# Down projection of a mixture-of-experts layer: four fp32 products per block of hidden units replaced by three fp32r products on split operands

## The chip, the cores and the metric

The kernel runs on one core of one Trainium2 chip. The metric is the time of one execution in device microseconds. The kernel before took 1434.62 us as the median of three runs (1431.06 to 1435.03).

A core has a matrix engine (TensorE, PE in the profile; PEld is its loading of stationary operands), a vector engine (VectorE, DVE), a scalar engine (ScalarE, ACT), GpSimd (POOL) and a queue engine (SyncE, SP) that here only issues DMAs. Each has its own instruction stream; they meet at semaphores.

## The reference

Four sublayers follow each other on x of 16 x 256 tokens of 128 values in fp32: attention, mixture of experts, attention, mixture of experts. Each computes `x = x + layernorm(f(layernorm(x)))`. Only the last one is touched by the change:

```python
shared = jax.nn.silu(xf @ Sg) * (xf @ Su) @ Sd
probs = jax.nn.softmax(xf @ Wr, axis=-1)
topk_p, topk_i = jax.lax.top_k(probs, K)                 # 2 of 16 experts
cw = zeros.at[arange(T)[:, None], topk_i].add(topk_p)
y = jax.nn.silu(xf @ wg) * (xf @ wu) @ wd                # of each expert
out = sum over experts of y * c[:, None]  +  shared
```

The shared expert has 128 hidden units, each of the 16 others has 64.

## The kernel before

**Stages.** Four functions, one for each sublayer, run one after the other; weights and x stay in SBUF. The last one, `second_ffn` (from L2262), is the stage of the change. It starts at about 1222 us of the span.

**Tiles and loops.** The 4096 tokens are cut into NT = 8 blocks of TOK = 512, a block into TT = 4 tiles of 128. The hidden units are cut into NQ = 9 groups of 128: q = 0 is the shared expert, q = 1 to 8 are pairs of routed experts. All experts are computed for all tokens, and the routing weight (0 for experts not chosen) is multiplied in. Each engine runs its own loop over steps k = 0 to 9, most of them in a hardware loop (`token_steps`). In step k the up projections are those of block k, the down projections those of block k - 1, and the result of block k - 2 is normalised and added to X. The order inside a step is written out by hand for each engine, and waits on semaphores tie the engines together.

**TensorE (L2360).** At the head of a step it does the last down projection (q = 8) of the block before last, then the router (L2410 to L2412, twelve small matmuls), then up(0), up(1), down(0), up(2), down(1) and so on to up(8), the transposes of the next block's normalised input zc (L2364), and down(7). Before down(5) it transposes the routing weights cw (L2428). `up` multiplies the transposed input with the gate and the up weights of group q. It does so in fp32r, with input and weights each split into a high half and a low half: hi x hi, hi x lo and lo x hi, three matmuls of 512 columns into each of two PSUM tiles (L2392 to L2394). `down` is one fp32 product per tile of 128 tokens (L2379), with the gated hidden values as the stationary operand and wd as the moving one:

```python
last = nc.tensor.matmul(ps_y[:, t * D:(t + 1) * D], src, a["wd"][:, q * D:(q + 1) * D], ...)
```

So y comes out in ps_y with tokens on the partitions. The profile shows a down projection as eight matmuls of 128 x 128.

**ScalarE (L2441).** For each q it computes silu of the gate product (L2458) into a ring of three tiles s. After silu(0) it copies ps_y into acc (L2462). After silu(1) it computes the router's Exp (L2465), with a table load ahead of it and one ahead of silu(2). Before silu(7) it copies the transposed gates gt. At the end of the step it casts the next block's transposed input to its high half xh (L2469).

**VectorE (L2471).** `hidden(q)` multiplies s with the up product from PSUM into h (L2551), for block k. `by_gate(q)` multiplies h of block k - 1 with the gate row spread over the partitions, gb, into p, a ring of two tiles (L2538). For each q from 1 on it does by_gate(q), then hidden(q); hidden(0) comes in q = 1 and waits for down(0) of the block before, which reads h[0]. Spread between these stand: the routing chain (maximum and shift of the logits before q = 1, softmax after hidden(2), first choice after hidden(3), second choice and cw ahead of hidden(4)), the statistics of y after hidden(1) (L2579), their aggregation after hidden(2) (L2584), normalising y after hidden(7) (L1642), and at the end of the step the input's low half xl (L2478).

**GpSimd (L2603).** One copy of the next block's input (zc, L2611); variance plus epsilon and its power -0.5 (ve, L2623, and rs, L2625) for y; the addition of normalised y to X (L2629).

**SyncE (L2334).** It writes gt to DRAM, reads it back spread over the partitions into gb, in four pairs of groups, and stores the finished rows of X.

Of the kernel before, what the change touches and what calls it, by code (L numbers as in the profile page):

```python
# [23 lines left out]
P = 128  # L24
# [18 lines left out]
def clip(n, top):  # L43

    return min(max(n, 0), top)
# [2216 lines left out]
def second_ffn(nc, X, Z, ident, a, out):  # L2262
# [5 lines left out]
    LAST = NT + 1  # L2268
    LINKS = 2 * BEST_LINKS + 6
# [4 lines left out]
    with ExitStack() as ctx:  # L2274
# [18 lines left out]
        p = sb("p", [P, 2, TOK])  # L2293
# [6 lines left out]
        acc = sb("acc", [P, TOK])  # L2300
# [12 lines left out]
        gates_out, p_ready = sem("gates_out"), sem("p_ready")  # L2313
        gates_in = [sem(f"gates_in{n}") for n in range((NQ - 1) // 2)]
# [15 lines left out]
        def gate_count(k, q):  # L2330

            return (NQ - 1) * clip(k - 1, NT) + q

# [27 lines left out]
        def _(pe):  # L2361
# [40 lines left out]
            for st in token_steps(pe, LAST, 2):  # L2402
# [12 lines left out]
                for q in range(1, NQ - 1):  # L2415
# [26 lines left out]
        def _(act):  # L2442
            act.wait_ge(last_full, TURNED)
            nc.scalar.copy(yT[:, :], ps_y[:, 0:S]).then_inc(turned_copied, 1)
            for st in token_steps(act, LAST, 3):
                k = st.k
                for q in range(NQ):
# [11 lines left out]
                    if q == 0 and live(k - 2):  # L2459
                        act.wait_ge(down_done, st.at(lambda k: NQ * (k - 1)))  # L2460
                        wait(act, x_new, st.at(lambda k: k - 2))
                        nc.scalar.copy(acc[:, :], ps_y[:, :]).then_inc(y_copied, 1)  # L2462
# [9 lines left out]
        def _(dve):  # L2472
# [53 lines left out]
            for st in token_steps(dve, LAST, 2):  # L2526
# [3 lines left out]
                def by_gate(q):  # L2530
# [6 lines left out]
                    wait(dve, down_done, st.at(lambda k: NQ * (k - 1) + q - 1 - (q == 1)))  # L2537
# [239 lines left out]
```

## Time and profile before

| | us |
|---|---|
| median of three runs | 1434.62 |
| profiled execution | 1432.57 |
| its span, first to last instruction | 1430.8 |
| TensorE busy | 1297.7 (91%) |
| VectorE busy | 1085.9 (76%) |
| ScalarE busy | 971.8 (68%) |
| GpSimd busy | 745.5 (52%) |

All numbers of the views come from the one profiled execution. Shares are of the span. Matmuls overlap each other: their durations are modelled ends, so the distance from start to start says what one costs. A row of the timeline gives start and duration of one instruction, or of several alike that follow each other (x8), and in brackets the idle time of the engine just before it with what ended it.

### The profile page before, as it was taken

What the parts mean: (1) busy time and instruction counts of PE and PEld (TensorE: products, weight loads), DVE (VectorE), ACT (ScalarE), POOL (GpSimd) and SP (SyncE); (2) the same over time, 40 slices, a digit from 0 to 9 for tenths busy, and PEclk for the clock granted to TensorE, in tenths of its full rate; (3) what the DMA queues carried; (4) which work ended last, traced back from release to release, by engine and by line L of the source; (5) the groups of instructions that cost most, each with busy time, mean ns of one, the idle gap of its engine ahead of it and who ended that gap; (6) DMA issues with size and microseconds to landing.
All of it is one profiled execution on the core that took longest, in us unless ns stands there. A gap on an engine that the chain in (4) does not pass through costs nothing. (4 is left out here: it accounts for less than half of the span.)

```text
span 1430.8 us, 34177 instructions
## 1 busy us (share of the span) xinstructions
PE 1297.7 (91%) x12121; PEld 987.2 (69%) x12121; DVE 1085.9 (76%) x3011; ACT 971.8 (68%) x1499; POOL 745.5 (52%) x981
## 2 busy tenths in 40 slices
PE   2899999999999788999828999999999998799997
PEld 2556666666665477899726777777777776688886
DVE  5578888888877679566567898889888776476766
ACT  1588888888888555888714777777777777344441
POOL 4676566688764357788585554555454330101112
PEclk9799999999999889999958999999999999899999
DMA  6010000011111012222122111111111110225253
GB/s 239 15 24 20 21 23 20 24 30 32 31 30 42 18 39 72 64 75 83 56 80 59 49 49 48 48 47 48 48 47 38 40 40 20 55 66 132 69 134 82
DMA packets 84429, 77.20 MB, mean 54 GB/s; under 512 B 18224, under 2 KB 72240, under 8 KB 83888
## 3 DMA queue, kind: packets, MB, share of 16 engines
q1 hardware_dynamic: 80176, 66.73, 17.5%
q0 software_dynamic: 4096, 8.40, 1.9%
q8 instruction: 95, 1.56, 0.5%
q14 instruction: 62, 0.51, 0.1%
HBM read 36.26 MB, written 13.63 MB: 35 GB/s over the span
## 5 line engine op out<-in xcount | busy, mean ns | idle before, releaser
L545 ACT ACTIVATE a_p<-a_ps_s 128x1024 f32<-128x1024 f32 x256 | 258.3, 1030 | 22.1 <-PE a_ps_s L404 21.6
L1318 DVE TENSOR_REDUCE a_qt<-a_ps_d 128x2 fp32r<-128x512 f32 x256 | 174.9, 690 | 43.0 <-PE a_ps_d L1097 37.2
L655 DVE TENSOR_REDUCE a_qt<-a_ps_d 128x2 fp32r<-128x512 f32 x256 | 174.7, 688 | 39.8 <-PE a_ps_d L415 38.0
L827 POOL TENSOR_TENSOR a_rn<-a_ss,a_half 128x16 f32<-128x16 f32 x56 | 162.7, 2921 | 1.3
L1219 ACT ACTIVATE a_pg<-a_ps_s 128x1024 f32<-128x1024 f32 x128 | 125.8, 1024 | 24.2 <-PE a_ps_s L1086 22.6
L422 PE MATMUL a_ps_o<-a_p,a_v 128*32 128x256 f32 x2048 | 128.3, 390 | 3.7 <-ACT a_p L545 3.7
L1097 PE MATMUL a_ps_d<-a_kpad,a_qs 128*128 128x512 f32 x256 | 126.3, 496 | 3.8 <-DVE a_qt L1318 1.5
L415 PE MATMUL a_ps_d<-a_kpad,a_qs 128*128 128x512 f32 x256 | 126.9, 496 | 1.9 <-DVE a_qt L655 1.4
L2458 ACT ACTIVATE f_s<-f_ps_g 128x512 f32<-128x512 f32 x72 | 43.1, 599 | 97.6 <-PE f_ps_g L2394 97.4
L1506 POOL DMA_INDIRECT a_picked<-ys,rows x64 | 67.3, 1051 | 61.5 <-PE a_ps_d L1097 50.5
L2179 DVE TENSOR_TENSOR f_sl<-f_s,f_sh 128x512 fp32r<-128x512 f32 x78 | 59.3, 798 | 51.5 <-ACT f_sh L1987 51.4
L422 PEld LDWEIGHTS a_ps_o<-a_p,a_v 128*32 128x32 f32 x2048 | 60.6, 111 | 52.5 <-issue 21.2
L1075 PE MATMUL a_ps_a<-ident,a_qt 128*128 128x128 f32 x512 | 77.4, 274 | 1.4 <-ACT a_kc L1237 0.8
L190 POOL DMA_INDIRECT xs<-Z,r_at x64 | 70.2, 1097 | 16.0 <-issue 15.2
L1241 ACT CAST a_qsm<-a_ps_a 128x512 fp32r<-128x512 f32 x64 | 37.6, 588 | 58.4 <-PE a_ps_a L1075 58.4
L415 PEld LDWEIGHTS a_ps_d<-a_kpad,a_qs 128*128 128x128 f32 x256 | 48.3, 189 | 37.5 <-issue 10.6
L2551 DVE TENSOR_TENSOR f_h<-f_s,f_ps_u 128x512 f32<-128x512 f32 x72 | 48.7, 686 | 33.1 <-PE f_ps_y L2379 19.1
L2379 PEld LDWEIGHTS f_ps_y<-wd,f_p 128*128 128x128 f32 x512 | 63.9, 191 | 9.1 <-DVE f_p L2538 6.0
L2379 PE MATMUL f_ps_y<-wd,f_p 128*128 128x128 f32 x512 | 67.3, 278 | 2.3 <-DVE f_p L2538 1.8
L1147 PE MATMUL a_ps_o<-a_pg,a_v 128*32 128x256 f32 x1024 | 68.5, 385 | 0.4 <-ACT a_pw L1245 0.4
L1097 PEld LDWEIGHTS a_ps_d<-a_kpad,a_qs 128*128 128x128 f32 x256 | 48.2, 190 | 29.3 <-issue 11.6
L1245 ACT ACTIVATE a_pw<-a_ps_s 128x1024 f32<-128x1024 f32 x64 | 65.9, 1030 | 0.1
(385 smaller groups left out, 3786.6 us busy)
## 6 DMA issues: line engine op xcount, KB each, us to landing
a_kpad<-a_kc SPq DMA_DIRECT2D x512, 32.0 KB
f_gb<-spread SPq DMA_DIRECT2D x64, 256.0 KB, 5.3
a_kpad<-a_kq SPq DMA_DIRECT2D x256, 32.0 KB, 1.8
f_xin<-xs SPq DMA_DIRECT2D x39, 128.0 KB, 2.1
ys<-f_yout SPq DMA_DIRECT2D x39, 128.0 KB, 2.1
w<-in_w SPq DMA_DIRECT2D x2, 2304.0 KB, 11.8
out_x<-X SPq DMA_DIRECT2D x8, 256.0 KB, 6.6
xs<-f_zero SPq DMA_DIRECT2D x15, 128.0 KB, 2.0
```

The costliest lines, as they stand in the source:

```text
L190: nc.gpsimd.indirect_dma_start(xs, bass.IndirectOffsetOnAxis(rt["at"][:, k, tile:tile + 1], 0), Z[:, tile * D:(tile + 1) * D], None).then_ ...
L415: nc.tensor.matmul(bank(st.k, f"m{part}")[:, :], qs2[:, (st.k - 1) % 2, t * P:(t + 1) * P], kpad[:, u % PAD_RING, 2 * c:2 * c + 2, :].rear ...
L422: last = nc.tensor.matmul(ps_o[SLOT * j:SLOT * (j + 1), half * S:(half + 1) * S], v32[:, u % V_RING, t, j, :], probs[:, u % 2, j, t, :], s ...
L545: nc.scalar.activation(probs[:, u % 2, 2 * c:2 * c + 2, :, :].rearrange("p a b c -> p (a b c)"), ps_s[:, 2 * c:2 * c + 2, :].rearrange("p ...
L655: nc.vector.tensor_reduce(qt2[:, (k - PEAK) % 4, 2 * part:2 * part + 2, SHIFT], bank(k, f"m{part}")[:, :].rearrange("p (a b) -> p a b", b= ...
L827: nc.gpsimd.tensor_tensor(rn[:, part * c:(part + 1) * c], ss[:, part * c:(part + 1) * c], half[:, 0:c], ALU.pow).then_inc(rn_ready, 1)
L1075: last = nc.tensor.transpose(ps_a[:, n:n + P], stacked(src[:, (u // NG) % 2, kind, t * H + t0:t * H + t0 + G, :]), ident[:, :])
L1097: nc.tensor.matmul(bank(k, f"m{part}")[:, :], qs[:, k % 2, t * P:(t + 1) * P], kpad[:, k % PAD_RING, GLOBAL, 2 * c:2 * c + 2, :].rearrange ...
L1147: nc.tensor.matmul(ps_o[SLOT * j:SLOT * (j + 1), 0:S], v32[:, u % V_RING, t, j, :], pg[:, u % 2, j, t, :], start=t == 0, stop=t == TPB - 1)
L1219: nc.scalar.activation(pg[:, u % 2, 2 * c:2 * c + 2, :, :].rearrange("p a b c -> p (a b c)"), ps_s[:, 2 * c:2 * c + 2, :].rearrange("p a b ...
L1318: nc.vector.tensor_reduce(qt[:, b % 2, GLOBAL, n:n + 2, SHIFT], bank(k, f"m{part}")[:, :].rearrange("p (j s) -> p j s", s=S), AX.X, ALU.ma ...
L2379: last = nc.tensor.matmul(ps_y[:, t * D:(t + 1) * D], src, a["wd"][:, q * D:(q + 1) * D], start=q == 0 and t == 0, stop=q == NQ - 1 and t ...
```

## The change

The down projection is turned round and split. `down(q)` becomes three fp32r matmuls of 512 columns, with wd's high or low half as the stationary operand and the split gated values as the moving one: wdh x ph, wdl x ph, wdh x pl. y then has the 128 features on the partitions and tokens along the free dimension. What follows from that:

- ScalarE makes the high half ph[q] of every p[q] by a cast to fp32r (`high`), after silu(q) in the same q, and that of h[0] in q = 4 (`high_first`).
- GpSimd makes every low half: pl = p - ph (`low`), nine a step. Order on GpSimd: zc, low(1) to low(4), the low half of h[0], low(5), ve and rs, low(6) to low(8), addition to X.
- p becomes a ring of four. VectorE computes by_gate(q + 1) ahead of hidden(q) (by_gate(1) and by_gate(2) before hidden(0)), and waits for the low half that read the ring's slot rather than for a down projection. hidden(0) waits for the low half of h[0] of the block before.
- ps_y is copied to yb rather than acc (ScalarE), and TensorE transposes yb back into a PSUM tile ps_b after down(1) (four transposes). Statistics and normalising read ps_b and stand later: statistics after hidden(3), ahead of the first choice; aggregation after hidden(4); normalising after hidden(8), ahead of xl.
- wd is split once, in step 0: ScalarE casts it to wdh after silu(2), VectorE makes wdl after hidden(8).

The core of the diff:

```diff
@@ TensorE @@
                         pe.wait_ge(last_step, LAST_Y)
+                        pe.wait_ge(last_step, WD_LO)
                     wait(pe, y_copied, st.at(lambda k: k - block))
-                else:
-                    pe.wait_ge(p_ready, st.at(lambda k: gate_count(k + 1 - block, q)))
-                for t in range(TT):
-                    src = h[:, 0, t * P:(t + 1) * P] if q == 0 else p[:, q % 2, t * P:(t + 1) * P]
-                    last = nc.tensor.matmul(ps_y[:, t * D:(t + 1) * D], src, a["wd"][:, q * D:(q + 1) * D],
-                                            start=q == 0 and t == 0, stop=q == NQ - 1 and t == TT - 1,
-                                            skip_group_check=True)
-                last.then_inc(down_done, 1)
+                pe.wait_ge(ph_ready, st.at(lambda k: half_count(k - block, q)))
+                hi, lo = [w[:, q * D:(q + 1) * D] for w in (wdh, wdl)]
+                nc.tensor.matmul(ps_y[:, :], hi, ph[:, half_at(q), :], start=q == 0, stop=False)
+                nc.tensor.matmul(ps_y[:, :], lo, ph[:, half_at(q), :], start=False, stop=False)
+                pe.wait_ge(pl_ready, st.at(lambda k: half_count(k - block, q)))
+                nc.tensor.matmul(ps_y[:, :], hi, pl[:, half_at(q), :], start=False, stop=q == NQ - 1
+                                 ).then_inc(down_done, 1)
...
+                    if live(k - 2) and q == TURN_BACK:
+                        pe.wait_ge(y_copied, st.at(lambda k: k - 1))
+                        wait(pe, y_normed, st.at(lambda k: k - 2))
+                        for t in range(TT):
+                            last = nc.tensor.transpose(ps_b[:, t * P:(t + 1) * P], yb[:, t * P:(t + 1) * P],
+                                                       ident[:, :])
+                        last.then_inc(y_turned, 1)
@@ ScalarE @@
+            def high(st, q):
+                act.wait_ge(p_ready, st.at(lambda k: gate_count(k, q)))
+                wait(act, down_done, st.at(lambda k: NQ * (k - 1) + q - 1 - (q <= HALVES)))
+                nc.scalar.copy(ph[:, half_at(q), :], p[:, q % P_RING, :]).then_inc(ph_ready, 1)
...
+                    if live(k - 1) and q > 0:
+                        high(st, q)
+                    if live(k) and q == FIRST_AT:
+                        high_first(st)
...
+                    if k == 0 and q == 2:
+                        nc.scalar.copy(wdh[:, :], a["wd"][:, :]).then_inc(turned_copied, 1)
@@ VectorE @@
-                    wait(dve, down_done, st.at(lambda k: NQ * (k - 1) + q - 1 - (q == 1)))
-                    nc.vector.tensor_tensor(p[:, q % 2, :], h[:, q, :], gb[:, q - 1, :], ALU.mult).then_inc(p_ready, 1)
+                    wait(dve, pl_ready, st.at(lambda k: half_count(k - 1, q - P_RING) if q > P_RING else
+                                              half_count(k - 2, q + P_RING) if k > 1 else 0))
+                    nc.vector.tensor_tensor(p[:, q % P_RING, :], h[:, q, :], gb[:, q - 1, :],
+                                            ALU.mult).then_inc(p_ready, 1)
...
                 for q in range(1, NQ):
-                    by_gate(q)
+                    for ahead in {1: (1, 2), NQ - 1: ()}.get(q, (q + 1,)):
+                        by_gate(ahead)
...
+                    if k == 0 and q == 8:
+                        dve.wait_ge(turned_copied, WD_HI)
+                        nc.vector.tensor_tensor(wdl[:, :], a["wd"][:, :], wdh[:, :].bitcast(F32), ALU.subtract
+                                                ).then_inc(last_step, 1)
-                    if q == 1 and live(k - 2):
-                        hold(dve, y_copied, st.at(lambda k: k - 1), passed)
+                    if q == 3 and live(k - 2):
+                        hold(dve, y_turned, st.at(lambda k: k - 1), passed)
                         for t in range(TT):
-                            last = nc.vector.bn_stats(bn[:, t, :], acc[:, t * D:(t + 1) * D])
+                            last = nc.vector.bn_stats(bn[:, t, :], ps_b[:, t * D:(t + 1) * D])
...
-                    if q == 7 and live(k - 2):
+                    if q == 8 and live(k - 2):
                         dve.wait_ge(rs_ready, st.at(lambda k: k - 1))
-                        normalise_tiles(nc, acc, mv, rs, acc).then_inc(y_normed, 1)
+                        wait(dve, x_new, st.at(lambda k: k - 2))
+                        normalise_tiles(nc, ps_b, mv, rs, acc).then_inc(y_normed, 1)
@@ GpSimd @@
+                def low(q):
+                    if not live(st.k - 1):
+                        return
+                    pool.wait_ge(ph_ready, st.at(lambda k: half_count(k - 1, q)))
+                    nc.gpsimd.tensor_tensor(pl[:, half_at(q), :], p[:, q % P_RING, :],
+                                            ph[:, half_at(q), :].bitcast(F32), ALU.subtract).then_inc(pl_ready, 1)
+                for q in range(1, FIRST_AT + 1):
+                    low(q)
+                if live(st.k):
+                    pool.wait_ge(ph_ready, st.at(lambda k: half_count(k, 0)))
+                    nc.gpsimd.tensor_tensor(pl[:, half_at(0), :], h[:, 0, :], ph[:, half_at(0), :].bitcast(F32),
+                                            ALU.subtract).then_inc(pl_ready, 1)
+                low(FIRST_AT + 1)
...
+                for q in range(FIRST_AT + 2, NQ):
+                    low(q)
```

`half_at(q)` is 2 for q = 0 and q % 2 otherwise, so ph and pl have two slots for the pairs and one for h[0]. `half_count(k, q)` is the number of halves that must be made when that of q of block k is.

## Rows read from the trace of the kernel before

**Rows 1.** The page's first part: busy time, share, instructions of each engine.

```profile
PE 1297.7 (91%) x12121; PEld 987.2 (69%) x12121; DVE 1085.9 (76%) x3011; ACT 971.8 (68%) x1499; POOL 745.5 (52%) x981
```

**Rows 2.** Busy time in a stretch: length, PE, PEld, DVE, ACT, POOL, clock, DMA.

```profile
1293.70:1317.50 23.80, 23.45 (x147) 20.31 (x146) 17.76 (x49) 9.85 (x15) 3.26 (x5) 1.00 0.42 98
```

**Rows 3.** Timeline (start, duration) of TensorE around one down projection.

```profile
1299.98 0.40 PE L2394 MATMUL f_ps_u<-xh,wl 128*128 128x512 f32 x1
1300.22 1.05 PE L2379 MATMUL f_ps_y<-wd,f_p 128*128 128x128 f32 x8
...
1301.34 0.39 PE L2393 MATMUL f_ps_g<-xl,wh 128*128 128x512 f32 x1
```

**Rows 4.** Timeline of one step, the instructions that the argument takes times from.

```profile
1293.69 0.28 PE L2410 MATMUL f_ps_t<-rwh,xh 128*128 128x16 f32 x1
...
1297.51 0.60 ACT L2458 ACTIVATE f_s<-f_ps_g 128x512 f32<-128x512 f32 x1 [0.32 <-PE f_ps_g L2394]
...
1299.18 1.28 DVE L2551 TENSOR_TENSOR f_h<-f_s,f_ps_u 128x512 f32<-128x512 f32 x2 [2.54 <-PE f_ps_y L2379]
...
1300.38 0.86 DVE L2579 BATCH_NORM_STATS2 f_bn<-f_acc 128x6 f32<-128x128 f32 x4
...
1301.07 0.60 ACT L2458 ACTIVATE f_s<-f_ps_g 128x512 f32<-128x512 f32 x1
...
1308.96 0.23 DVE L2570 TENSOR_TENSOR f_cw<-f_sel,f_ex 128x64 f32<-128x64 f32 x1
...
1309.69 0.60 PE L2428 MATMUL f_ps_t<-ident,f_cw 128*128 128x128 f32 x4
```

**Rows 5.** Timeline of the end of the step before that one.

```profile
1290.44 1.12 DVE L1642 TENSOR_SCALAR f_acc<-f_acc,f_mv,f_rs 128x128 f32<-128x128 f32 x4
...
1290.91 0.60 ACT L2458 ACTIVATE f_s<-f_ps_g 128x512 f32<-128x512 f32 x1 [1.69 <-PE f_ps_g L2394]
...
1291.40 0.60 PE L2364 MATMUL f_ps_t<-ident,f_zc 128*128 128x128 f32 x4
...
1291.82 1.47 POOL L2629 TENSOR_TENSOR X<-X,f_acc 128x512 f32 x1 [11.00 <-DVE f_acc L1642]
1291.84 1.95 PE L2379 MATMUL f_ps_y<-wd,f_p 128*128 128x128 f32 x16
...
1292.95 0.68 DVE L2478 TENSOR_TENSOR xl<-f_ps_t,xh 128x512 fp32r<-128x512 f32 x1
```

**Rows 6.** Timeline: the addition into X beside a gate product, and alone.

```profile
1409.38 0.68 DVE L2538 TENSOR_TENSOR f_p<-f_h,f_gb 128x512 f32<-128x512 f32 x1
...
1409.54 1.66 POOL L2629 TENSOR_TENSOR X<-X,f_acc 128x512 f32<-128x512 f32 x1 [10.11 <-DVE f_acc L1642]
...
1426.73 1.26 POOL L2629 TENSOR_TENSOR X<-X,f_acc 128x512 f32<-128x512 f32 x1 [1.23 <-DVE f_acc L1642]
```

**Rows 7.** Timeline in the second attention: a VectorE product begun inside a GpSimd subtraction.

```profile
788.62 0.73 POOL L1494 TENSOR_TENSOR a_kt<-a_proj,a_kt 128x256 fp32r<-128x256 f32 x1
788.91 0.53 DVE L1430 TENSOR_TENSOR heads<-bo 128x64 f32<-128x64 f32 x1
```

**Rows 8.** Groups by line: busy us, mean ns of one, idle before.

```profile
L1987 ACT CAST f_sh<-f_s 128x512 fp32r<-128x512 f32 x78 | 44.3, 620 | 0.0
...
L2625 POOL TENSOR_TENSOR f_rs<-f_ve,f_half 128x4 f32<-128x4 f32 x8 | 8.3, 1042 | 1.2 <-POOL f_ve L2623 0.9
...
L1624 DVE TENSOR_TENSOR f_sel<-f_key,f_first 128x64 f32<-128x64 f32 x16 | 3.6, 225 | 0.5
```

**Rows 9.** Timeline of the tail: first gate product, and copy of the last y.

```profile
1412.09 0.69 DVE L2538 TENSOR_TENSOR f_p<-f_h,f_gb 128x512 f32<-128x512 f32 x1 [1.30 <-DMA f_gb<-spread]
...
1422.16 0.59 ACT L2462 COPY f_acc<-f_ps_y 128x512 f32<-128x512 f32 x1 [9.86 <-PE f_ps_y L2379]
```

**Rows 10.** Timeline of TensorE at step 1's router, and a stretch behind it.

```profile
1245.53 0.28 PE L2410 MATMUL f_ps_t<-rwh,xh 128*128 128x16 f32 x1 [1.91 <-DVE xl L2478]
...
1248.40:1250.90 2.50, 2.50 (x7) 1.98 (x6) 0.01 (x1) 0.62 (x2) 0.00 (x0) 0.50 1.05 237
```

More of the change, by code:

```diff
@@ L2268, in second_ffn @@
     LAST = NT + 1
+    TURN_BACK = 2
+    P_RING, HALVES, FIRST_AT = 4, 2, 4
     LINKS = 2 * BEST_LINKS + 6
@@ L2292, in second_ffn @@
         h = sb("h", [P, NQ, TOK])
-        p = sb("p", [P, 2, TOK])
+        p = sb("p", [P, P_RING, TOK])
         lg, ex, key, sel1, sel2, far = [sb(n, [P, TT, E]) for n in ("lg", "ex", "key", "sel1", "sel2", "far")]
@@ L2299, in second_ffn @@
         half = sb("half", [P, TT])
-        acc = sb("acc", [P, TOK])
+        acc, yb = sb("acc", [P, TOK]), sb("yb", [P, TOK])
+        ph, pl = sb("ph", [P, HALVES + 1, TOK], F32R), sb("pl", [P, HALVES + 1, TOK], F32R)
+        wdh, wdl = sb("wdh", [P, NQ * D], F32R), sb("wdl", [P, NQ * D], F32R)
+        ps_b = pb("ps_b", [P, TOK])
         ps_g, ps_u = pb("ps_g", [P, 2, TOK]), pb("ps_u", [P, 3, TOK])
@@ L2313, in second_ffn @@
         gates_out, p_ready = sem("gates_out"), sem("p_ready")
+        ph_ready, pl_ready = sem("ph_ready"), sem("pl_ready")
+        y_turned = sem("y_turned")
+        WD_HI, WD_LO = 2, 9
         gates_in = [sem(f"gates_in{n}") for n in range((NQ - 1) // 2)]
@@ L2332, in gate_count, with half_at, half_count @@
             return (NQ - 1) * clip(k - 1, NT) + q
+        def half_at(q):
+            return HALVES if q == 0 else q % HALVES
+        def half_count(k, q):
+            if q == 0:
+                return 1 if k == 0 else NQ * (k - 1) + FIRST_AT + 2
+            return NQ * k + 1 + q + (q > FIRST_AT and live(k + 1))
         @block.sync
@@ L2444, in _, with high_first @@
             nc.scalar.copy(yT[:, :], ps_y[:, 0:S]).then_inc(turned_copied, 1)
+            def high(st, q):
+                act.wait_ge(p_ready, st.at(lambda k: gate_count(k, q)))
+                wait(act, down_done, st.at(lambda k: NQ * (k - 1) + q - 1 - (q <= HALVES)))
+                nc.scalar.copy(ph[:, half_at(q), :], p[:, q % P_RING, :]).then_inc(ph_ready, 1)
+            def high_first(st):
+                act.wait_ge(h_done, st.at(lambda k: NQ * k + 1))
+                wait(act, down_done, st.at(lambda k: NQ * (k - 1) + 1 if k > 0 else 0))
+                nc.scalar.copy(ph[:, half_at(0), :], h[:, 0, :]).then_inc(ph_ready, 1)
             for st in token_steps(act, LAST, 3):
@@ L2460, in _ @@
                         act.wait_ge(down_done, st.at(lambda k: NQ * (k - 1)))
-                        wait(act, x_new, st.at(lambda k: k - 2))
-                        nc.scalar.copy(acc[:, :], ps_y[:, :]).then_inc(y_copied, 1)
+                        wait(act, y_turned, st.at(lambda k: k - 2))
+                        nc.scalar.copy(yb[:, :], ps_y[:, :]).then_inc(y_copied, 1)
+                    if live(k - 1) and q > 0:
+                        high(st, q)
+                    if live(k) and q == FIRST_AT:
+                        high_first(st)
                     if q == 1 and live(k):
@@ L2575, in _ @@
                         last_batch(q)
-                    if q == 1 and live(k - 2):
-                        hold(dve, y_copied, st.at(lambda k: k - 1), passed)
+                    if k == 0 and q == 8:
[4 more added lines that the diff above has]
+                        hold(dve, y_turned, st.at(lambda k: k - 1), passed)
                         for t in range(TT):
-                            last = nc.vector.bn_stats(bn[:, t, :], acc[:, t * D:(t + 1) * D])
+                            last = nc.vector.bn_stats(bn[:, t, :], ps_b[:, t * D:(t + 1) * D])
                         last.then_inc(bn_done, 1)
-                    if q == 2 and live(k - 2):
+                    if q == 4 and live(k - 2):
                         hold(dve, bn_done, st.at(lambda k: k - 1), passed)
```

3 lines of the change are left out of this document (2 added, 1 removed).

## Prediction

> **What bounds the kernel now.** Read first the page's busy shares [rows 1]: TensorE has 91%, but that is a mean over stages, so the next view is the busy time of one step of the second feed-forward, the only stage that the diff touches [rows 2]. A full step, router to router, takes 23.8 us; TensorE is busy for 23.45 of them, VectorE for 17.76, ScalarE for 9.85, GpSimd for 3.26. So TensorE sets the step and GpSimd is nearly free. Then the timeline of that step, for the waits and for the room that the engines have.
>
> I count from the start of the step's router matmuls, 1293.69, as 0 [rows 4]. silu(1) starts at 3.82, then two table loads stand around Exp, and silu(2) starts at 7.38. VectorE's routing chain ends with cw at 15.50; TensorE transposes it at 16.00 without waiting, so the chain has 0.5 us of room. At the end of a step xl, VectorE's last work, ends at 1293.63 and the router starts 0.06 later [rows 5, 4]. So VectorE nearly binds at two places already.
>
> **TensorE's part.** A 512-column fp32r matmul takes 0.23 us (1299.98 to 1300.22 [rows 3]). With a down projection from 1300.22 on, the second matmul of the next up projection starts at 1301.34; with none it would be 0.23 behind. So a down projection costs 1.12 - 0.23 = 0.89 us. Three fp32r products of the same shape cost 3 x 0.23 = 0.70: 0.2 us less, 1.8 us in a step of nine. The four new transposes of yb cost what those of zc do, 1291.40 to 1291.84 = 0.44 [rows 5]. TensorE alone gives back 1.3 us per step.
>
> **What is added elsewhere.** ScalarE: nine copies to fp32r at 0.62 [rows 8] = 5.6 us per step; its load becomes 15.5 of 23.8. GpSimd: nine subtractions with two SBUF inputs. The nearest row is the addition into X of the same size: 1.26 when nothing else runs, 1.66 beside a gate product [rows 6]. I take 1.26, 11.3 us per step, and price the rest by itself below. Once, in step 0: the copy of wd, at most 1152/512 x 0.62 = 1.4 us on ScalarE, with room there, and its low half on VectorE, at most 1152/512 x 0.68 = 1.5, some 1.3 if 0.2 of an instruction is fixed. The latter stands ahead of xl, for which TensorE idles 1.9 us there already [rows 10]: +1.3. The statistics (0.86 [rows 4]; reading PSUM may add or save a tenth) move from q = 1, where VectorE sat behind Exp's table loads anyway, to q = 3, on the routing chain. Normalising (1.12 [rows 5]) moves from q = 7 to behind hidden(8), directly ahead of xl.
>
> **The chain behind each down projection.** A gate product (0.69), the copy (0.62), the subtraction (1.26), and 0.2 to GpSimd's start (1291.56 to 1291.82 [rows 5]) make 2.8 us; a pair of up and down takes 2.1. The ring of four and the gate one ahead cover that in the steady part. But ScalarE's copy stands behind silu, and there the cover ends three times. (a) High(1) precedes Exp, so silu(2) comes at 8.0; high(2) ends at 9.2, low(2) at 10.7. TensorE has up(3) and two of down(2)'s products done by 9.4: it waits 1.3 us. (b) low(6) stands on GpSimd behind the power for rs, 1.04 us [rows 8], and comes 0.8 late. (c) At the end, xl ended 2.7 us after silu(8) began (1290.91 to 1293.63 [rows 5]); now silu, hidden, normalising and xl follow each other, 0.60 + 0.69 + 1.12 + 0.68 = 3.1: 0.4 more. TensorE's work and these waits added up along the step make 25.1 us, 1.3 more than before, with no price yet on what VectorE and GpSimd do to each other.
>
> **That price.** Does a GpSimd instruction hold up VectorE? Inside this stage only GpSimd yields: the gate at 1409.38 takes its usual 0.68, and the add started under it takes 1.66 instead of 1.26, as if it had waited for the gate's end [rows 6]. But in the attention stage a VectorE product of 64 columns, both inputs in SBUF, started at 788.91 inside a GpSimd subtraction that ran from 788.62 to 789.35, and ended at 789.44: 0.53 us, against 0.225 for the like of it [rows 7, 8]. So whoever comes second waits for the other's end. An operation with an input in PSUM (hidden, xl, now the statistics) shows no such wait: xl took 0.68 beside the add of 1291.82 [rows 5].
>
> The Trainium skill's page "SBUF — State Buffer", section "Who interferes with whom", says it as a rule: VectorE with two SBUF inputs and GpSimd reading SBUF share an interface, it is held for a whole instruction, and the loser fully blocks. The trace agrees (the product ended 0.09 us after GpSimd). By the stage's own rows alone, VectorE never waiting, a step would be the 25.1 us above, and perhaps one more where GpSimd yields; by the rule it is what follows.
>
> Both must now go in turn: low halves 11.3, gates 8 x 0.69 = 5.5, eleven small two-input operations of the routing chain 2.5, the add 1.3, together over 20 us of each step, with dependencies between them. I follow a step on that basis. low(2) runs from 9.4 to 10.7, so the scaling of ex, ready at 9.7, ends at 10.8. low(3) takes over until 11.9, so gate(4), ready at 10.8, ends at 12.5. hidden(3) 13.2, statistics 14.0, first maximum 14.25. low(4), begun at 13.3, holds the comparison until 14.7; low(0) follows until 15.8 and holds the next product. The first choice ends at 16.4, gate(5) at 17.1; of the second choice one comparison stands behind low(5) until 19.3, and cw is ready at 19.8. Before, it was 15.5. TensorE has ended up(6) at 16.5 and waits 3.3 us for cw; the wait under (a) lies inside that. Then transposes to 20.3, down(5) 21.0, up(7) 22.4. hidden(4) and the aggregation come only after cw, so rs is ready at 22.9, low(6) at 24.2, down(6) ends at 24.45, up(8) at 25.85. As in (c): hidden(8) 26.9, normalised 28.0, xl 28.7. A step is 28.7 us, 4.9 more than 23.8.
>
> **The sum.** Steps 2 to 7: 6 x 4.9 = 29.4. Step 1 has the contention, but neither statistics nor normalising: +3.3. Step 0: +1.3. The tail: gates and low halves take turns with nothing else to fill the time, 0.69 + 1.26 - 0.1 = 1.85 us for each of eight, and the power comes once: 16 us from the first gate to the last product, where it was 1412.09 to 1422.1, 10.0, before [rows 9]. As the last low half and down come behind that, +7.4; the transposes of the last y and their handing over +0.8. Together 42 us. The profiled execution took 1432.57 (span 1430.8), so 1474; it lies 2 us under the median of the runs shown, which I leave to the range.
>
> **Rivals.** (1) VectorE is not held up: 7 x 1.3 + 1.3 + a tail at 1.26 apiece (+3) = 13, at 1446. For it: the gate of rows 6 wasn't stretched. Against: the rows of the attention stage; and a gate of this stage never met a long GpSimd operation that began first. (2) Faster: ScalarE and GpSimd stay ahead of TensorE everywhere, the statistics fit into the 2.5 us that hidden(0) waited for down(0) [rows 4] and no longer waits, and TensorE goes on setting the step: 7 x -1.3, step 0 hidden, tail even, about 1424. It decides at low(2), which must be there 9.4 us into the step, where I have 10.7, and at cw, at 16.5, where I have 19.8. Against: the two table loads ahead of silu(2) are in every step. (3) It doesn't do what it says, three products being no cheaper than 0.89: spoken against by the up projections of the same shape; and as TensorE would no longer set the step, it would hardly show. (4) Worse: the waits bring TensorE's clock down. After 1.9 us of idling and a router it was granted 0.50 from 1248.4 to 1250.9, the lower of its two levels [rows 10]. At half the clock an up projection behind cw would cost 6 x 0.23 = 1.4 more; the wait for low(6) hides most of that. Hidden nowhere it is 7 x 1.4, 1484, and with subtractions at 1.4 instead of 1.26 about 1494.
>
> **Chances and range.** The main course 0.62 (its own range 1458 to 1494); rival 1 with all between it and the main course 0.23; rival 2 0.07; beyond 1494 by rival 4 0.05; waits and gains that cancel 0.03. About 0.3% is what a measurement of this kernel can tell from no change. So faster 0.07, same 0.03, slower 0.90. The range, 1443 to 1494, takes in rival 1.
>
> **What would show it.** The three new products start 0.23 apart. The step, router to router, is 28.7 (25.1 in rival 1, 22.5 in rival 2). TensorE waits 3.3 us a step ahead of cw's transposes, released by VectorE. Gates and routing operations take up to 1.3 more than 0.69 and 0.22 where a subtraction began first; subtractions take 1.3 to 1.9. The third product of down(2) or down(6) waits for GpSimd. The prediction is wrong if the gates stay at 0.69 throughout, if cw is ready when up(6) ends, or if a step stays under 24.

## The result, and the profile after

The changed kernel takes 1484.32 us (median; 1479.55 to 1490.38), the kernel before 1432.72 (1430.17 to 1435.57): a ratio of 1.0364, with a 95% interval of 1.0342 to 1.0386. The forecast was 1474 us, slower, in a range of 1443 to 1494. The profiled execution has a span of 1481.5 us, 50.7 more than before.

First the whole page's shares, which answer to [rows 1]:

```profile
PE 1310.0 (88%) x11793; PEld 977.7 (66%) x11793; DVE 1131.9 (76%) x3012; ACT 1009.9 (68%) x1572; POOL 839.2 (57%) x1053
```

VectorE is busy 46.0 us longer, with only one instruction more. To see where the span's 50.7 us lie I divide both traces at the start of VectorE's copy of the logits, of which each step has one:

| stretch | before, us | after, us | more | forecast |
|---|---|---|---|---|
| start to first copy | 1225.25 | 1224.55 | -0.70 | 0 |
| step 0 | 21.82 | 24.67 | 2.85 | 1.3 |
| step 1 | 24.32 | 29.48 | 5.16 | 3.3 |
| steps 2 to 6 | 5 x 23.82 | 5 x 29.76 | 29.66 | 24.5 |
| step 7 and tail | 40.27 | 54.03 | 13.76 | 13.1 |

The busy times of such steps (1, 3, 4 and 6) answer to [rows 2]; the columns are length, PE, PEld, DVE, ACT, POOL, granted clock, share of the DMA engines, GB/s:

```profile
1249.22:1278.70 29.48, 25.79 (x102) 20.28 (x103) 20.64 (x37) 13.92 (x23) 12.40 (x10) 0.85 0.29 68
...
1308.49:1337.52 29.03, 24.55 (x106) 18.94 (x106) 23.07 (x50) 14.47 (x24) 14.78 (x13) 0.93 0.31 75
1337.52:1367.57 30.05, 25.50 (x106) 19.61 (x107) 23.16 (x50) 14.46 (x24) 14.80 (x13) 0.90 0.32 78
...
1397.86:1427.48 29.62, 24.29 (x106) 18.50 (x106) 22.93 (x49) 14.36 (x24) 14.62 (x12) 0.94 0.33 76
```

VectorE went from 17.76 to about 23.1 us in a step, and TensorE no longer runs at 1.00. Who is held up is seen in VectorE's timeline of the step that begins at 1337.52 (start, duration, instruction, idle before it):

```profile
1342.40 1.72 DVE L2583 TENSOR_TENSOR f_p<-f_h,f_gb 128x512 f32<-128x512 f32 x1
...
1346.79 0.85 DVE L2648 TENSOR_TENSOR f_ex<-f_ex,f_inv 128x64 f32<-128x64 f32 x1
1347.76 1.59 DVE L2583 TENSOR_TENSOR f_p<-f_h,f_gb 128x512 f32<-128x512 f32 x1
...
1351.56 1.22 DVE L1622 TENSOR_TENSOR f_key<-f_key,rev 128x64 f32<-128x64 f32 x1
...
1355.31 0.95 DVE L1624 TENSOR_TENSOR f_sel<-f_key,f_first 128x64 f32<-128x64 f32 x1
...
1356.56 0.22 DVE L2617 TENSOR_TENSOR f_cw<-f_sel,f_ex 128x64 f32<-128x64 f32 x1
```

and in GpSimd's of the same stretch:

```profile
1342.29 1.29 POOL L2679 TENSOR_TENSOR f_pl<-f_p,f_ph 128x512 fp32r<-128x512 f32 x1 [5.14 <-ACT f_ph L2475]
1346.27 2.53 POOL L2679 TENSOR_TENSOR f_pl<-f_p,f_ph 128x512 fp32r<-128x512 f32 x2 [2.70 <-ACT f_ph L2475]
1350.15 1.29 POOL L2679 TENSOR_TENSOR f_pl<-f_p,f_ph 128x512 fp32r<-128x512 f32 x1 [1.35 <-ACT f_ph L2475]
1351.41 1.30 POOL L2686 TENSOR_TENSOR f_pl<-f_h,f_ph 128x512 fp32r<-128x512 f32 x1
1354.92 1.26 POOL L2679 TENSOR_TENSOR f_pl<-f_p,f_ph 128x512 fp32r<-128x512 f32 x1 [2.21 <-ACT f_ph L2475]
```

The gate begun at 1342.40 falls into the subtraction of 1342.29 to 1343.58 and takes 1.72 instead of 0.69. The comparison at 1351.56, 0.22 by itself, ends 0.07 us behind the subtraction of 1351.41; the one at 1355.31 ends 0.08 behind that of 1354.92. VectorE is cw's maker, and cw is late. TensorE, same step:

```profile
1335.72 0.28 PE L2428 MATMUL f_ps_t<-rwh,xh 128*128 128x16 f32 x1 [0.36 <-DVE xl L2522]
...
1337.90 0.63 PE L2411 MATMUL f_ps_g<-xl,wh 128*128 128x512 f32 x1
1338.33 0.63 PE L2412 MATMUL f_ps_g<-xh,wl 128*128 128x512 f32 x1
...
1341.53 0.39 PE L2396 MATMUL f_ps_y<-f_ph,f_wdh 128*128 128x512 f32 x1
1341.76 0.40 PE L2397 MATMUL f_ps_y<-f_ph,f_wdl 128*128 128x512 f32 x1
1341.99 0.40 PE L2399 MATMUL f_ps_y<-f_pl,f_wdh 128*128 128x512 f32 x1
1342.23 0.39 PE L2410 MATMUL f_ps_g<-xh,wh 128*128 128x512 f32 x1
...
1356.91 0.77 PE L2446 MATMUL f_ps_t<-ident,f_cw 128*128 128x128 f32 x4 [3.28 <-DVE f_cw L2617]
...
1357.90 0.63 PE L2397 MATMUL f_ps_y<-f_ph,f_wdl 128*128 128x512 f32 x1
1358.33 0.63 PE L2399 MATMUL f_ps_y<-f_pl,f_wdh 128*128 128x512 f32 x1
...
1360.82 0.39 PE L2412 MATMUL f_ps_u<-xh,wl 128*128 128x512 f32 x1
```

A down projection costs three spacings of 0.23, and later 3.28 us are lost ahead of the transposes of cw. Matmuls stand 0.43 apart, the lower of the clock's two levels, at two places: at the head of the step, behind the router, until 1340.0, and behind the wait for cw until 1360.8. The tail's rows, which answer to [rows 9], show GpSimd with the power between its low halves:

```profile
1456.34 8.03 POOL L2679 TENSOR_TENSOR f_pl<-f_p,f_ph 128x512 fp32r<-128x512 f32 x5 [1.28 <-ACT f_ph L2475]
...
1465.09 1.33 POOL L2693 TENSOR_TENSOR f_rs<-f_ve,f_half 128x4 f32<-128x4 f32 x1
1466.39 2.50 POOL L2679 TENSOR_TENSOR f_pl<-f_p,f_ph 128x512 fp32r<-128x512 f32 x2
```

### The profile page after: what moved, and what is told of

It is laid out like the page before. It is cut to its first block and busy times, and to the rows that moved or that the text cites. A ratio compares the mean times of both kernels' runs of the same rounds, so it can differ in the third digit from the quotient of the medians.

```text
span 1481.5 us, 33825 instructions
## 1 busy us (share of the span) xinstructions
PE 1310.0 (88%) x11793; PEld 977.7 (66%) x11793; DVE 1131.9 (76%) x3012; ACT 1009.9 (68%) x1572; POOL 839.2 (57%) x1053
## 5 line engine op out<-in xcount | busy, mean ns | idle before, releaser
L545 ACT ACTIVATE a_p<-a_ps_s 128x1024 f32<-128x1024 f32 x256 | 258.3, 1030 | 21.7 <-PE a_ps_s L404 21.1
L2679 POOL TENSOR_TENSOR f_pl<-f_p,f_ph 128x512 fp32r<-128x512 f32 x64 | 84.6, 1330 | 94.9 <-ACT f_ph L2475 94.9
L2179 DVE TENSOR_TENSOR f_sl<-f_s,f_sh 128x512 fp32r<-128x512 f32 x78 | 59.1, 797 | 51.4 <-ACT f_sh L1987 51.3
L2475 ACT CAST f_ph<-f_p 128x512 fp32r<-128x512 f32 x64 | 39.4, 615 | 49.2 <-DVE f_p L2583 40.5
L2583 DVE TENSOR_TENSOR f_p<-f_h,f_gb 128x512 f32<-128x512 f32 x64 | 65.4, 1036 | 2.0 <-DMA f_gb<-spread 0.4
```

What stands on the lines that cost most here:

```text
L545: nc.scalar.activation(probs[:, u % 2, 2 * c:2 * c + 2, :, :].rearrange("p a b c -> p (a b c)"), ps_s[:, 2 * c:2 * c + 2, :].rearrange("p ...
L2679: nc.gpsimd.tensor_tensor(pl[:, half_at(q), :], p[:, q % P_RING, :], ph[:, half_at(q), :].bitcast(F32), ALU.subtract).then_inc(pl_ready, 1)
```

## The experiments

The theory: GpSimd's low halves and VectorE's operations with two operands in SBUF hold each other up; VectorE carries the routing chain, and TensorE waits for it. The rivals: the nine low halves cost by being late for the third product; or the gain is eaten elsewhere in the change (copies, normalising, transposes).

**1. No low halves.**

```diff
-                nc.tensor.matmul(ps_y[:, :], hi, pl[:, half_at(q), :], start=False, ...
+                nc.tensor.matmul(ps_y[:, :], hi, ph[:, half_at(q), :], start=False, ...
```

The nine subtractions are left out too, and those who waited for them wait for the high half.

> The changed kernel without GpSimd's nine low halves a step: the third product takes ph again (part of the result's precision is left out), waits on a low half become waits on the high half. Theory (VectorE and GpSimd hold each other up, and the low halves come late): gates and routing operations fall back to 0.69 and 0.22 us, cw is ready about 16.3 us into a step, TensorE no longer waits for it; a step is 23.3 to 24.3 us and the whole 1430 to 1442. Rival (ScalarE's copies, the transposes and the moved statistics cost most): a step stays above 26 us, 1455 or more.

Measured: 1435.84, ratio 1.0030 (1.0016 to 1.0043). So 48 of the 52 us hang on the low halves, and what is left of the change, its gain and its costs together, comes to some 4 us. Two steps of it:

```profile
1272.84:1296.24 23.40, 21.99 (x106) 17.50 (x106) 17.68 (x50) 14.34 (x24) 3.33 (x4) 1.00 0.40 95
...
1320.80:1345.85 25.05, 23.62 (x106) 18.62 (x106) 17.76 (x50) 14.34 (x24) 3.32 (x4) 0.93 0.42 97
```

The cheaper products do show, as 23.40 against 23.82, but only in steps in which the clock holds.

**2. The same time on GpSimd, but only written.**

```diff
-                    nc.gpsimd.tensor_tensor(pl[:, half_at(q), :], p[...], ph[...].bitcast(F32), ALU.subtract)
+                    nc.gpsimd.memset(fill[:, half_at(q), :], 0.0)
```

> The changed kernel with each low half replaced by a GpSimd fill of 1416 columns, which takes as long (1.29 us by the fills of 1536 and 512 columns) but reads nothing; third product takes ph again. The latency behind the high half stays, the reading of SBUF goes. Theory (mutual holding up is what costs): gates 0.69, routing operations 0.22, a step of about 25 us as in the prediction's sum without that price, 1444 to 1452. Rival (the latency of GpSimd's 1.3 us behind each down projection costs): a step of 28 us or more, 1470 to 1485. If a fill holds the interface as well, gates stay stretched and it is like the changed kernel.

Measured: 1446.35, ratio 1.010 (1.008 to 1.012). GpSimd's nine fills take as long as the nine subtractions (1.28 us each), the third product waits for each, and yet 38 of the 48 us are gone. The gates' durations (minimum, median, maximum in ns, first and last start) without and with reading, this kernel and the changed one:

```profile
L2584 DVE TENSOR_TENSOR f_p<-f_h,f_gb x64: 656/685/694, 1248.6 to 1428.5; 128x512 f32<-128x512 f32 x64
```

```profile
L2583 DVE TENSOR_TENSOR f_p<-f_h,f_gb x64: 656/693/1804, 1249.9 to 1464.8; 128x512 f32<-128x512 f32 x64
```

A fill never holds up a gate; a subtraction does, by up to 1.1 us. Lateness alone costs the difference between experiments 2 and 1, about 10 us.

**3 and 4. Idle subtractions, and idle fills, put into the kernel before.** Nobody uses what they make.

```diff
+                for q in (1, 2, 3, 4, 0, 5):
+                    more(q)    # waits for gate q, then: gpsimd.tensor_tensor(fo, fa, fb, subtract), or gpsimd.memset(fo, 0.0)
                 if live(st.k - 2):      # epsilon, power
...
+                for q in (6, 7, 8):
+                    more(q)
                 if live(st.k - 2):      # X add
```

> The kernel before with nine GpSimd subtractions a step added, of the low half's size, on tiles that nobody else uses, each begun after a gate product; nothing waits for them. Theory: VectorE's gates and routing operations are stretched by up to 1.3 us although nothing depends on GpSimd, cw comes late; a step grows by 2 to 4 us from 23.8, 1446 to 1462. Rival (only GpSimd yields, or only the dependency on the low half costs): 1430 to 1436, gates at 0.69.

> The same with nine fills of 1416 columns, which take as long and read nothing. Theory (the holding up is by the reading of SBUF): as the kernel before, 1430 to 1437, gates at 0.69. Rival (any busy GpSimd slows VectorE): as the one with subtractions.

Measured: subtractions 1472.33, ratio 1.0283 (1.0254 to 1.0312); fills 1451.43, ratio 1.0139 (1.012 to 1.0157). Both cost more than I said, and the fills were to cost nothing. With the subtractions the gates are stretched although nothing waits for GpSimd:

```profile
L2541 DVE TENSOR_TENSOR f_p<-f_h,f_gb x64: 673/691/1740, 1247.6 to 1459.6; 128x512 f32<-128x512 f32 x64
```

24.8 of its 40 us lie in steps 2 to 6. What the fills cost is seen in a step of their kernel (one row of GpSimd, two of VectorE):

```profile
1338.71 2.51 POOL L2635 MEMSET f_fo<- 128x1416 f32 x2
...
1339.51 2.36 DVE L1642 TENSOR_SCALAR f_acc<-f_acc,f_mv,f_rs 128x128 f32<-128x128 f32 x4
1341.79 0.68 DVE L2541 TENSOR_TENSOR f_p<-f_h,f_gb 128x512 f32<-128x512 f32 x1
```

The four normalisings, from SBUF into SBUF with one tensor operand, took 2.36 us instead of 1.12 [rows 5], while the gates stayed at 0.69. And in the tail the power stood behind five fills:

```profile
1427.79 4.94 POOL L2635 MEMSET f_fo<- 128x1416 f32 x4 [0.50 <-DVE f_p L2541]
1432.70 0.23 POOL L2641 TENSOR_SCALAR f_ve<-f_mv 128x4 f32<-128x4 f32 x1
```

Where it was at 1415.38 before, it came at 1433.01 here; the stretch from the last logits to the end is 50.2 us against 40.3. That delay is of my own making, by the order of the queue, and the kernel with subtractions has it too (55.1 us).

**5. The fills apart from the normalising.**

```diff
-                for q in (1, 2, 3, 4, 0, 5): more(q)     # then epsilon, power, more(6..8), X add
+                for q in (1, 2, 3, 4): more(q)           # then epsilon, power, more(0), more(5), X add
+                for q in (6, 7, 8): more(q)
```

> The kernel before with the same nine fills a step, but the last three behind the X add, and epsilon and power ahead of fills 5 and 6, so that no fill lies beside the normalising and none ahead of the last step's power. In the run with the fills in a row the gates kept their 0.69 us, one of four normalisings took 1.6 us instead of 0.34 in each step, and the tail was 10 us longer because the power stood behind five fills. My theory: those two are the whole 18.7 us, so the time is that of before, 1435 us (1431 to 1439). Rival: the fills cost VectorE or TensorE something by being there: 1443 to 1452.

Measured: 1438.26, ratio 1.0036 (1.0025 to 1.0046). Full steps are those of before, with GpSimd four times as busy:

```profile
1321.65:1345.46 23.81, 23.46 (x147) 20.33 (x147) 17.75 (x49) 9.85 (x15) 14.44 (x14) 1.00 0.42 102
```

So that miss is settled for the full step: nine fills cost nothing where no normalising meets them. Some 6 us are left, outside these steps; in the profiled execution 5.4 of them lie behind the last logits, where four normalisings took 3.06 us instead of 1.12.

**6. Statistics late, normalising behind xl,** in the changed kernel.

```diff
-                    if q == 3 and live(k - 2):   # statistics
+                    if q == 5 and live(k - 2):
-                    if q == 4 and live(k - 2):   # aggregation
+                    if q == 6 and live(k - 2):
-                    if q == 8 and live(k - 2):   # normalising: now behind split_x; epsilon, power behind all low halves
```

> The changed kernel with the statistics moved from iteration 3 to 5, their aggregation from 4 to 6, epsilon and power put behind all low halves on GpSimd, and the normalising put behind xl. My theory: VectorE's own chain sets the step (choices, then cw, then the rest up to xl), so what lies ahead of cw (four statistics, 0.88 us) and ahead of xl (four normalisings from PSUM, 1.36 us) is paid in full: about 2.0 us a step in the six steps that have them, 1472 us (1466 to 1477). Rival: TensorE and GpSimd set the end of the step (the third product waits for the last low halves), VectorE has that time to spare: 1480 to 1488.

Measured: 1477.67, ratio 1.0313 (1.028 to 1.0347): 7 us less than the changed kernel, where I had said 12, and just above the range. Part was given back by a new meeting. GpSimd and VectorE, one behind the other:

```profile
1307.07 1.30 POOL L2698 TENSOR_TENSOR X<-X,f_acc 128x512 f32 x1 [1.67 <-DVE f_acc L1642]
...
1307.22 1.22 DVE L2606 TENSOR_TENSOR f_lg<-f_lg,f_m 128x64 f32<-128x64 f32 x1
```

The X add, which used to run under the router's matmuls, now runs into the next step's first two-operand operation, which takes 1.22 us instead of 0.22. VectorE's busy time in a step rose from 23.05 to 23.98.

**7. Low halves by VectorE,** each behind the hidden of its iteration.

```diff
+                    nc.vector.tensor_tensor(pl[:, half_at(q), :], src, ph[:, half_at(q), :].bitcast(F32), ALU.subtract)
-                    nc.gpsimd.tensor_tensor(pl[:, half_at(q), :], p[...], ph[...].bitcast(F32), ALU.subtract)
```

> The changed kernel with all nine low halves by VectorE, each behind the hidden of its iteration; GpSimd keeps the copy, epsilon, power and X add. My theory (VectorE and GpSimd hold each other up over the low halves): VectorE then pays nine subtractions of 0.69 us, 6.2 us a step, and none of the 5.3 us of stretching; five of them lie ahead of cw (3.4 us), so cw is ready at about 19 us of the step instead of 21, and the step is 26 to 27.5 us: 1462 us (1450 to 1470). Rival: the subtraction costs VectorE as much as the stretching (6.2 against 5.3) and nothing is gained, 1480 to 1492; if holding up is not the cause at all, more, as VectorE simply has 6.2 us more to do: 1500 or above.

Measured: 1485.74, ratio 1.0371 (1.0339 to 1.0404): the rival, and my forecast fell. A step:

```profile
1312.57:1343.37 30.80, 25.52 (x106) 19.34 (x106) 23.25 (x58) 14.43 (x24) 3.33 (x4) 0.89 0.38 89
```

VectorE has 23.25 us to do, much as in the changed kernel (23.05). Without low halves it has 17.7 (experiment 1), so nine subtractions of its own add 5.5 and being held up by GpSimd's adds 5.3. No run ties the two prices to each other; that they are alike passes here for chance.

**8. The same, low halves 4 and 0 earlier.** In experiment 7 TensorE's long wait (3.58 us) had moved from cw to low half 4, behind the choices.

```diff
-                    if q == FIRST_AT + 1: low(0)
-                    low(q)
+                    for n in {3: (3, 4), 4: (0,)}.get(q, (q,)): low(n)
```

> The kernel with all low halves by VectorE, with two of them put earlier: low half 4 right behind low half 3, ahead of the statistics and both routing choices, low half 0 one iteration earlier. In the run before, cw was ready 17.0 us behind the router's first matmul (after: 21.1, before: 15.5), but TensorE waited 3.58 us for low half 4, which stood behind the choices. My theory (without the holding up the choices come early, and that run lost its gain to an order of its own): the wait of 3.6 us goes and with it most of the slow clock behind it (1.6 us), cw comes 0.6 us later; step 26 to 27.5 us instead of 30.8: 1457 us (1448 to 1468). Rival: subtractions on VectorE cost what holding up costs, wherever they stand: 1475 to 1486.

Measured: 1488.18, ratio 1.0386 (1.0366 to 1.0406). The theory fell again, and the time is above the rival's range too. The wait for low half 4 goes, but 1.31 us for cw and 2.19 for low half 5 come in its place, and VectorE has its 23.2 us in 30.9. It isn't one wait that sets this step.

**9. Experiments 8 and 6 together,** both edits as shown:

```diff
+                    for n in {3: (3, 4), 4: (0,)}.get(q, (q,)): low(n)
+                    if q == 5 and live(k - 2):   # statistics; aggregation at 6, normalising behind split_x
```

> The same (low halves by VectorE, 4 and 0 early) with the statistics in iteration 5, their aggregation in 6, and the normalising behind xl. With GpSimd's low halves gone, nothing is there to give the 2.2 us back (in the run with the low halves on GpSimd the normalising behind xl pushed the X add into the next step's first gated products, and about half came back). Theory: 1 to 2 us a step less than the kernel without this move, 1445 us (1436 to 1458); it would beat the kernel before only at a step under 24 us, which VectorE's 23 us of work hardly leave. Rival: TensorE or ScalarE sets that step by then and nothing changes: within 3 us of the kernel without the move.

Measured: 1468.99, ratio 1.0258 (1.0237 to 1.0279), 19 us less than experiment 8, where I had put 1 to 2 us a step, some 12 in all. The time itself lies outside my 1436 to 1458, which stood on experiment 8's failed forecast. Steps are 27.5 us with the same or more work on VectorE:

```profile
1305.60:1333.12 27.52, 24.60 (x106) 18.42 (x106) 23.93 (x59) 14.45 (x24) 3.36 (x5) 0.94 0.37 88
```

What went is VectorE's idle time, 3.7 us a step instead of 7.7. The normalising fills 1.3 of the 1.6 us in which VectorE waited for the router; where the rest went was not divided further. This is the fastest version with all three products, and it doesn't reach the kernel before.

**10. The transposes of cw one iteration later,** in the changed kernel.

```diff
-                    if live(k) and q == 6:   # TensorE: cw transposes; ScalarE's copy likewise from 7 to 8
+                    if live(k) and q == 7:
```

> The changed kernel with the four transposes of cw on TensorE one iteration later (behind up(7) instead of up(6)) and ScalarE's copy of them one iteration later too. My theory: TensorE's wait of 3.3 us ahead of cw is a sign of VectorE being late and only in part a cost: of the 9.2 us from cw to the end of xl VectorE is busy for 7.9, so at most 1.3 us a step can come back: 1475 us (1470 to 1482). Rival: the wait is a cost in full, with the slow clock behind it (3.3 us, and about 1.6 us of stretched matmuls, in seven steps): 1450 to 1460. A third way: the gates then come too late for the next step's first gated product: 1490 or above.

Measured: 1478.2, ratio 1.0325 (1.0288 to 1.0362): 6 us less, within my range. TensorE's wait for cw is gone, and steps 2 to 6 take 29.0 us in the mean. So 0.8 of the 3.3 us per step came back. TensorE now waits elsewhere, 1.1 us for low(6) among others: the work behind cw on VectorE and GpSimd sets the rest.

**11. TensorE kept busy during the wait.**

```diff
+                    if live(k) and live(k - 1) and q == 6:
+                        pe.wait_ge(silu_done, st.at(lambda k: NQ * k + 6))
+                        for _ in range(12):
+                            nc.tensor.matmul(ps_g[:, 1, :], wh[:, 7, 0, :], xh[:, :], start=True, stop=True)
                     if live(k) and q == 6:
                         pe.wait_ge(cw_ready, ...)
```

> The changed kernel with twelve idle 128x128 by 128x512 matmuls a step (into a bank that the next up projection overwrites) in TensorE's wait ahead of cw, so that it is busy while it waits; 12 spacings of 0.23 us, 2.8 us, against waits of 3.0 us in the mean. If the granted clock falls because TensorE stood idle there, it stays at 2.4 GHz, up(7) loses its stretching of 8 matmuls by 0.2 us, and the step ends about 1.3 us earlier (what VectorE waits for up(8) now): 1475 us (1470 to 1480). Rival: the clock falls all the same, or the path is VectorE's anyway: 1482 to 1490.

Measured: 1475.48, ratio 1.0308 (1.0272 to 1.0344), 9 us less with twelve idle matmuls more per step. Behind cw the matmuls are now 0.23 apart in every full step, here in the one that begins at 1302.57:

```profile
1317.20 2.96 PE L2445 MATMUL f_ps_g<-xh,wh 128*128 128x512 f32 x12
1320.66 0.65 PE L2450 MATMUL f_ps_t<-ident,f_cw 128*128 128x128 f32 x4 [0.50 <-DVE f_cw L2621]
...
1321.39 0.39 PE L2397 MATMUL f_ps_y<-f_ph,f_wdl 128*128 128x512 f32 x1
1321.62 0.39 PE L2399 MATMUL f_ps_y<-f_pl,f_wdh 128*128 128x512 f32 x1
```

That step and the next:

```profile
1302.57:1330.89 28.32, 25.68 (x118) 19.60 (x118) 23.08 (x49) 14.35 (x24) 15.23 (x13) 1.00 0.33 82
1330.89:1360.65 29.76, 27.18 (x118) 20.75 (x118) 23.05 (x49) 14.36 (x24) 15.21 (x13) 0.94 0.34 82
```

Where the granted clock stays at 1.00 the step is 28.3; the second step, where it fell to 0.94, is 1.4 longer. Its slow matmuls do not stand behind cw but at its head, behind the router:

```profile
1331.30 0.63 PE L2412 MATMUL f_ps_g<-xh,wl 128*128 128x512 f32 x1
1331.73 0.63 PE L2410 MATMUL f_ps_u<-xh,wh 128*128 128x512 f32 x1
```

In the changed kernel slow matmuls followed the idle wait in four of the five full steps; filling the wait ended that. A slow head costs 1.4 us and is left in two of the five, where the changed kernel has it in three. In experiment 11 TensorE's useful work still waits for cw, in experiment 10 it does not, and at a granted 1.00 both take 28.3 us: waiting for cw costs nothing by itself, only the slow matmuls behind it do.

**All together**, means over the full steps 2 to 6, us (the difference is what VectorE waits):

| kernel | step | VectorE busy | difference | clock |
|---|---|---|---|---|
| before | 23.82 | 17.76 | 6.1 | 1.00 |
| no low halves (1) | 24.02 | 17.71 | 6.3 | 0.93 to 1.00 |
| fills instead (2) | 24.83 | 17.68 | 7.2 | 0.93 to 1.00 |
| before, idle subtractions (3) | 28.77 | 21.93 | 6.8 | 0.92 to 1.00 |
| before, idle fills (4) | 25.71 | 19.01 | 6.7 | 0.94 to 1.00 |
| before, fills apart (5) | 23.83 | 17.76 | 6.1 | 1.00 |
| after | 29.76 | 23.05 | 6.7 | 0.89 to 0.94 |
| statistics late (6) | 28.83 | 23.98 | 4.8 | 0.89 to 1.00 |
| low halves by VectorE (7) | 30.76 | 23.25 | 7.5 | 0.89 |
| two of them earlier (8) | 30.86 | 23.17 | 7.7 | 0.89 |
| 8 and 6 together (9) | 27.50 | 23.80 | 3.7 | 0.94 |
| transposes late (10) | 28.99 | 22.75 | 6.2 | 0.93 to 1.00 |
| TensorE kept busy (11) | 28.87 | 23.04 | 5.8 | 0.94 to 1.00 |

VectorE waits some 6 to 7 us in most of these steps (for the router, for down(0) or silu behind Exp's tables, for the last up projection). What is added to its 17.8 us, by holding up or by work, comes on top, unless an order fills the idle stretches, as in experiments 6 and 9.

## Why the prediction was right, and where its steps missed

**Direction and mechanism held.** VectorE is held as in [rows 7]: the comparison at 1351.56 ends 0.07 us behind GpSimd's subtraction. Experiments 1 and 2 put about 38 of the 52 us on GpSimd's reading, and experiment 3 shows such holding up without any other part of the change. The Trainium skill's page "SBUF — State Buffer", section "Who interferes with whom", says that two SBUF inputs contend with a GpSimd instruction that reads SBUF, not with one that only writes. The gates agree: 694 ns at most beside fills, 1804 beside subtractions. The same section of the Trainium skill lists `tensor_scalar`, which has one tensor operand, among the operations that can contend, when it runs in a two-port mode. The normalisings of experiment 4 are such operations and were held by fills (2.36 us instead of 1.12); which mode they ran in no row shows.

**The products.** 0.23 apart, as said. Rival 3 is out.

**cw and TensorE's wait.** In the step shown cw ended at 21.06 us (1356.78 - 1335.72) where I had 19.8, and the wait is 3.28 us where I had 3.3. That the wait fits there is luck: up(6) was late by about as much as cw, both behind the slow head of that step. In steps with a fast head cw itself came out (next table).

**The step: mis-sized.** 29.7 us in the mean, router to router, where I had 28.7. The five full steps one by one, beside those of experiment 11; "slow" counts the spacings of 0.43 us at the head of the step and behind cw:

| step | slow, head + cw | cw ready | length | (11): slow | cw ready | length |
|---|---|---|---|---|---|---|
| 2 | 0 + 11 | 19.2 | 29.68 | 0 + 0 | 19.2 | 28.04 |
| 3 | 0 + 5 | 19.5 | 28.78 | 0 + 0 | 19.5 | 28.32 |
| 4 | 5 + 6 | 21.1 | 30.30 | 7 + 0 | 20.9 | 29.76 |
| 5 | 8 + 7 | 21.0 | 30.29 | 0 + 0 | 19.5 | 28.33 |
| 6 | 7 + 0 | 20.8 | 29.62 | 7 + 0 | 21.0 | 29.81 |

With no slow matmul the course that I followed comes out, if 0.4 to 0.7 us too long: 28.0 to 28.3. The term that failed is the clock. Rival 4 priced it behind cw alone; at the head of a full step I put it at nothing, although [rows 10] show it behind a router. A slow head delays cw by 1.5 us and the step by as much, and nothing hides it. Behind cw "the wait for low(6) hides most of that" was borne out where five to seven spacings were slow (0.5 us more than experiment 11's like steps), but not where eleven were (1.6 more). Over steps 2 to 6 that makes 4.4 us at the heads and 3.0 behind cw, less 2.2 by which the course was too long: 5.2 of the 9.2 us by which the stretches behind the first copy exceed the forecast's (51.4 against 42.2). That rival 4's sum, 1484, is the time measured is luck, as it lays 1.4 us on each of seven steps and all of it behind cw. What decides whether a head is slow stays open: in experiment 11 waits of 0.3 and 0.4 us, for low(8) and xl, stand ahead of slow heads and fast ones alike.

**Normalising and wdl: mis-sized.** From PSUM a normalising takes 404 ns, not 342: 1.36 us for four, where I took 1.12. wdl by itself takes 1.37 (experiment 1), close to my 1.3, but in the changed kernel it begins inside the first low half and takes 2.04, a meeting that I had not looked for; GpSimd's copy that follows then stands behind wdl and takes 1.74, where the copy is 0.61 in experiment 1:

```profile
1243.32 1.27 POOL L2686 TENSOR_TENSOR f_pl<-f_h,f_ph 128x512 fp32r<-128x512 f32 x1 [0.72 <-DVE Z L2539]
1243.76 2.04 DVE L2625 TENSOR_TENSOR f_wdl<-wd,f_wdh 128x1152 fp32r<-128x1152 f32 x1
1244.53 1.74 POOL L2663 COPY f_zc<-Z 128x512 f32<-128x512 f32 x1
...
1249.22 0.22 DVE L2603 COPY f_lg<-f_ps_t 128x64 f32<-128x64 f32 x1 [2.82 <-PE f_ps_t L2430]
```

The last of these rows (GpSimd, VectorE, GpSimd and VectorE, in order of time) has the other part: VectorE waits 2.82 us for the logits, where it waits 1.60 before, because TensorE, idle for 3.88, runs the router's matmuls 0.21 apart instead of 0.11. So step 0 grew by 2.85 instead of 1.3: wdl 1.1, holding up 0.6, the slow router 1.2. Without low halves (experiment 1) the first and the last of these are there too, and step 0 grew by 2.3.

**Step 1: mis-sized.** +5.2 against +3.3. Its granted clock is 0.85, and twelve spacings at its head are slow. In experiment 11, with six slow there, none behind cw and a clock of 0.94, step 1 is 1.1 us shorter; the rest of the 1.9 us was not divided.

**The tail held.** 16 us were forecast from the first gate to the last product; the trace has 1454.16 to 1471.2, 17.0. With step 7 the stretch grew by 13.8 instead of 13.1.

**Rival 1,** that VectorE is not held up, is what experiment 2 shows for GpSimd work that doesn't hold it: 1446.35 us, where I had 1446. That the totals meet so closely is partly luck, as its full steps (24.8) are below my 25.1 and its first steps and tail above what I had. **Rival 2** needed cw at 16.5; even with no low halves at all (experiment 1), when cw came at 15.8 to 15.9 in steps with a fast head, the time is 1435.84, so in this order of the work the faster outcome was out of reach.

**What I had not priced:** that moving the work to VectorE costs the same. The forecast treated being held up as the fault of GpSimd's choice; by experiments 7 to 9 the fault lies as much in nine 512-column operations more, on or against an engine whose chain already nearly bound at two places.

## What to carry to other kernels

Before work is given to an idle GpSimd, count the instructions of VectorE with two operands in SBUF beside which it will run, and charge VectorE with it: here a low half of 1.29 us on GpSimd cost VectorE 0.59, about as much as the same work on VectorE itself (0.62). Look for the engine whose idle time is made of waits that can't be filled: in this kernel its load plus those waits was the step, however idle its average looked. And if TensorE comes to wait, price slow matmuls too, at each place where it may run slow: here they cost 0.5 to 1.6 us behind the long wait and 1.4 at the head of a step.

## What the runs showed of the hardware

- A fill on GpSimd (1.28 us, write only) doesn't touch VectorE's products, but it holds up a single-operand normalising from SBUF to SBUF: in the step shown four of them took 1.24 us more, and the longest took 2493 ns instead of 342. The same normalising from PSUM is slower (404 ns) and was never stretched, 410 ns at most with GpSimd's subtractions and 412 with its fills.
- GpSimd's subtractions were hardly held up themselves: 1290 ns in the median, 1748 at most. A copy behind a long VectorE subtraction was: 1.74 us instead of 0.61.
- In the step shown an idle stretch of 3.28 us was followed by some 3.5 us of matmuls at the lower clock, 0.43 apart; with TensorE kept busy through that wait they stayed 0.23 apart in every full step. Slow matmuls at the head of a step were left in two of five.
